# Attention by chunks of 512 tokens and then by tiles, with the shared expert split during it

## The diff under test

- Attention goes by four chunks of 512 tokens: four tiles of x are normalised and turned and their V is made; then Q of all four heads and their scores for the chunk, added in four PSUM banks; among these, tile by tile, the turning and V of the next chunk and the gates of this one. The mixed values are made later, in the loop over tiles.
- `mix` makes O of one tile: 4 heads times 2 products of 128x128 by 128 columns (before: products of 512 columns, one head and four sequences at a time).
- In the tile loop VectorE takes O from PSUM, applies gamma and beta in two operations instead of three, and ScalarE makes the second norm's rows.
- All 17 pieces of the shared expert are loaded and split by ScalarE and VectorE in the attention part: 8 ahead of the tile loop and 9 within it. The three up products of tile 0 come at the last steps of that loop, from a tile turned on the chip.
- There is one block, so no engine waits for all others between the parts. All 17 pieces of expert 0 are split by ScalarE and VectorE in steps 2 to 7. The choice of experts is cut into parts that stand between the operations of steps 1 to 3.
- SBUF tensors get fixed addresses, and overlap where their lives don't.

```diff
-        plan = [("V", 0, c) for c in range(4)] + [("Q", 0, c) for c in range(4)]
...
-            for kind, h, c in plan:
-                for i in TURNED_BEFORE.get((kind, h, c), ()):
-                    turn_xn(i)
-                if (kind, h, c) == ("Q", 0, 0):
-                    pe.wait_ge(xnT_ready, TILES)
-                    pe.wait_ge(ww_ready, 1)
...
+EARLY = 8
+PIECE_AT = {2: (8,), 5: (9,), 8: (10,), 11: (11,), 14: (12,), 16: (13,), 17: (14,), 18: (15,), 19: (16,)}
+TURNS = {s: range(3 * (s - 2), min(3 * (s - 1), NP)) for s in range(2, 8)}
...
+    plan = [("T", i) for i in range(4)] + [("V", i) for i in range(4)]
+    for c in range(CHUNKS):
+        plan += [("Q", c, h) for h in range(HEADS)]
+        for j in range(4):
+            plan += [("T", 4 * c + 4 + j)] if c + 1 < CHUNKS else []
+            plan += [("W", 4 * c + j)]
+            plan += [("V", 4 * c + 4 + j)] if c + 1 < CHUNKS else []
...
+        def mix(i):
+            for h in range(HEADS):
+                for tc in range(2):
+                    s0 = (i % 2) * P
+                    weights = AT[:, h, s0:s0 + P] if tc == 0 else AT[:, h, S:S + P] if i % 2 else ones[:, :]
+                    last = nc.tensor.matmul(O_bank[i % 2][:, h * HD:(h + 1) * HD], weights,
+                                            V[:, 2 * (i // 2) + tc, h * HD:(h + 1) * HD], start=(tc == 0), stop=(tc == 1))
...
+        for i in range(4):
+            turn_xn(i)
+        pe.wait_ge(wh_in, 16)
+        for i in range(4):
+            bank_free(("V", i))
+            values(i)
+        pe.wait_ge(ww_ready, 1)
+        for c in range(CHUNKS):
+            for h in range(HEADS):
+                bank_free(("Q", c, h))
+                query(c, h)
+            for h in range(HEADS):
+                scores(c, h)
+            if c == 0:
+                pe.wait_ge(w_split, KD)
+            for j in range(4 if c + 1 < CHUNKS else 2):
+                if c + 1 < CHUNKS:
+                    bank_free(("T", 4 * c + 4 + j))
+                    turn_xn(4 * c + 4 + j)
+                bank_free(("W", 4 * c + j))
+                gates(4 * c + j)
+                if c + 1 < CHUNKS:
+                    bank_free(("V", 4 * c + 4 + j))
+                    values(4 * c + 4 + j)
+        for t in range(TILES + 4):
+            if t < TILES:
+                if t == 0:
+                    pe.wait_ge(ones_set, 2)
+                    pe.wait_ge(at_ready, HEADS)
+                if t == 1:
+                    pe.wait_ge(act_evac, by_act[("W", 12)])
+                if t >= 2:
+                    pe.wait_ge(o_taken, t - 1)
+                mix(t)
+            if t < 2:
+                bank_free(("W", 14 + t))
+                gates(14 + t)
+            i = t - 1
+            if 0 <= i < TILES:
+                pe.wait_ge(z_ready, i + 1)
+                if i >= 2:
+                    pe.wait_ge(zT_ready, i - 1)
                 for k in range(KD):
...
+                    last = nc.tensor.transpose(zT_bank[i % 2][:, k * P:(k + 1) * P], gate[:, i, k * P:(k + 1) * P],
+                                               ident[:, :])
+                last.then_inc(z_turned, 1)
+            i = t - 2
+            if 0 <= i < TILES:
+                if i == 0:
+                    pe.wait_ge(act_evac, len(by_act))
+                    pe.wait_ge(w_split, 2 * KD)
+                pe.wait_ge(zT_ready, i + 1)
+                if i >= 2:
+                    pe.wait_ge(x2_ready, i - 1)
                 for g, (a, b) in enumerate(PARTS):
                     for k in range(KD):
+                        last = nc.tensor.matmul(wo_bank[i % 2][:, :], ZT[a][:, i % 2, k, :], wo[b][:, k, :],
+                                                start=(g == 0 and k == 0), stop=(g == 2 and k == KD - 1))
+                last.then_inc(wo_done, 1)
+            i = t - 3
+            if 0 <= i < TILES:
+                pe.wait_ge(xn2_ready, i + 1)
+                if i >= 1:
+                    pe.wait_ge(xn2T_ready, i)
+                if i == 1:
+                    pe.wait_ge(keep["x_lo"], 1)
+                for k in range(KD):
+                    last = nc.tensor.transpose(xn_bank[:, k * P:(k + 1) * P], xn[:, i % 2, k * P:(k + 1) * P], ident[:, :])
+                last.then_inc(xn2_turned, 1)
+            if t == TILES + 3:
+                pe.wait_ge(x2_ready, 15)
+                up_span(nc, keep, pe, 0, 2, 0)
+            i = t - 4
+            if 0 <= i < TILES:
+                if i == 0:
+                    pe.wait_ge(wr_in, 16)
+                pe.wait_ge(xn2T_ready, i + 1)
+                for k in range(KD):
+                    last = nc.tensor.matmul(logit_bank[:, i * E:(i + 1) * E], xn2T[:, i % 2, k, :], wr[:, k, :],
+                                            start=(k == 0), stop=(k == KD - 1))
+                last.then_inc(logits_done, 1)
+            if t == TILES + 1:
+                pe.wait_ge(zT_ready, 15)
+                pe.wait_ge(keep["split_other"], NU)
+                up_span(nc, keep, pe, 0, 0, 0)
+            if t == TILES + 2:
+                pe.wait_ge(zT_ready, 16)
+                up_span(nc, keep, pe, 0, 1, 0)
...
+        x_moments(0)
+        x_moments(1)
+        x_moments(2)
+        turned_low(0)
+        x_moments(3)
+        turned_low(1)
+        dve.wait_ge(ww_hi, 1)
+        nc.vector.tensor_tensor(wwT[1][:, :, :], S_bank[0][:, :].rearrange("p (h d) -> p h d", h=HEADS),
+                                wwT[0][:, :, :].bitcast(F32), ALU.subtract).then_inc(ww_ready, 1)
+        turned_low(2)
+        turned_low(3)
+        for i in range(4):
+            take_values(i)
+        for c in range(CHUNKS - 1):
+            x_moments(4 * c + 4)
+            x_moments(4 * c + 5)
+            if c == 0:
+                weights_low(0, wg, wg_raw)
+            if c == 1:
+                weights_low(KD, wo, wo_raw)
+            x_moments(4 * c + 6)
+            x_moments(4 * c + 7)
+            for j in range(4):
+                turned_low(4 * c + 4 + j)
+                take_values(4 * c + 4 + j)
+        for piece in range(RING):
+            low_piece(nc, keep, dve, piece)
+        dve.wait_ge(mask_in, 16)
+        for h in range(HEADS):
+            if h:
+                dve.wait_ge(at_ready, h)
+            weigh_positions(h)
+        for piece in range(RING, EARLY):
+            low_piece(nc, keep, dve, piece)
+        dve.wait_ge(gb_in, 32)
+        dve.wait_ge(keep["gates_ready"], 1)
+        for t in range(TILES + 4):
+            i = t - 3
+            if 0 <= i < TILES:
+                dve.wait_ge(wo_done, i + 1)
+                dve.wait_ge(x_again[i % ROWS], 16 * (i // ROWS + 1))
+                nc.vector.scalar_tensor_tensor(x2[:, i, :], wo_bank[i % 2][:, :], keep["tanh"][:, 0:1],
+                                               places[:, i % ROWS, :], ALU.mult, ALU.add).then_inc(x2_ready, 1)
+                dve.wait_ge(x2_ready, i + 1)
+                moments(x2[:, i, :], 2 * TILES + i)
+            if t < TILES:
+                dve.wait_ge(o_done, t + 1)
+                moments(O_bank[t % 2][:, :], TILES + t)
+                dve.wait_ge(mv_ready, turn_of[TILES + t])
+                if t:
+                    dve.wait_ge(z_ready, t)
+                nc.vector.scalar_tensor_tensor(Y[:, :], O_bank[t % 2][:, :], mv[:, TILES + t, 0:1], gamma[:, :],
+                                               ALU.subtract, ALU.mult).then_inc(o_taken, 1)
+            i = t - 1
+            if 0 <= i < TILES:
+                dve.wait_ge(zT_hi, i + 1)
+                nc.vector.tensor_tensor(ZT[1][:, i % 2, :, :], turned(zT_bank[i % 2]), ZT[0][:, i % 2, :, :].bitcast(F32),
+                                        ALU.subtract).then_inc(zT_ready, 1)
+            if t < TILES:
+                dve.wait_ge(o_taken, t + 1)
+                dve.wait_ge(rstd_ready, turn_of[TILES + t])
+                link(nc.vector.scalar_tensor_tensor(Y[:, :], Y[:, :], rstd[:, TILES + t:TILES + t + 1], beta[:, :],
+                                                    ALU.mult, ALU.add))
+                dve.wait_ge(act_evac, by_act[("W", t)])
+                nc.vector.tensor_tensor(gate[:, t, :], gate[:, t, :], Y[:, :], ALU.mult).then_inc(z_ready, 1)
+            if t == 4:
+                dve.wait_ge(keep["x_hi"], 1)
+                nc.vector.tensor_tensor(keep["xT"][1][:, :, :], turned(xn_bank), keep["xT"][0][:, :, :].bitcast(F32),
+                                        ALU.subtract).then_inc(keep["x_lo"], 1)
+            for piece in PIECE_AT.get(t, ()):
+                low_piece(nc, keep, dve, piece)
+    return sync, gpsimd, scalar, tensor, vector
...
+        mult(0, 0)
+        mult(0, 1)
+        mult(0, 2)
+        x_low(1)
+        dve.wait_ge(keep["logits_done"], TILES)
+        link(nc.vector.tensor_copy(keep["logits"][:, :], rank_bank[:, 0:TILES * E]))
+        for q in range(2):
+            dve.wait_ge(keep["xn2_out"][q], 16 * TILES // 2)
+        softmax_shift()
```

(182 more changed lines are left out.)

1724 lines of the change are left out of this document (775 added, 949 removed).

## What the kernel has to compute

```python
# attention: x is normalised by tokens, then
Q = einsum('bshd,hde->bshe', xh, Wh); K = einsum('bshd,hde->bshe', kh, Wh); V = K   # kh is the context
scores = einsum('bshe,bthe->bhst', Q, K) / sqrt(hd)
A = maximum(abs((scores * Dn).sum(axis=0)), 1.0)     # summed over ALL 8 sequences; Dn is zero for t > s
O = einsum('hst,bthe->bshe', A, V)
Y = (O - mu) / sqrt(var + GN_EPS) * gamma + beta
x = x + tanh(g0) * ((relu(x_norm @ wg) * Y) @ wo)
# feed-forward: x is normalised again, then
shared = silu(x @ sw1.T) * (x @ sw3.T) @ sw2.T
top_p, top_i = top_k(softmax(x @ wr.T), 2)           # 8 experts of the same shape as the shared one
x = x + tanh(g1) * (shared + the two chosen experts, weighed)
```

## Where the time went without the edit

| | |
|---|---|
| time, median of 3 runs | 924.82 us (924.49 to 926.9) |
| the profiled execution | 926.97 us, its span 925.1 us |
| TensorE (PE) busy | 883.4 us, 95% |
| PE's weight loads busy | 760.0 us, 82% |
| VectorE (DVE) busy | 388.2 us, 42% |
| ScalarE (ACT) busy | 241.2 us, 26% |
| GpSimd (POOL) busy | 403.0 us, 44% |
| granted clock of TensorE, mean | 0.982 of full |
| bytes moved by DMA | 129.57 MB, mean 140 GB/s |
| end of the attention block | about 233 us |

### Its profile

The page is one execution under the profiler, slowest core; times in us unless marked ns, Lnnn a source line. Parts: engine busy times, 40 slices in busy tenths (PEclk is TensorE's granted clock), DMA queues, the critical chain, the costliest instruction groups (busy, mean ns, idle before and its releaser), DMA issues.

```text
span 925.1 us, 14702 instructions
## 1 busy us (share of the span) xinstructions
PE 883.4 (95%) x4430; PEld 760.0 (82%) x4431; DVE 388.2 (42%) x801; ACT 241.2 (26%) x551; POOL 403.0 (44%) x494
## 2 busy tenths in 40 slices
PE   4799999999779999999999999999999999999997
PEld 3576688888658888888888888888888888888886
DVE  6643399885775432222222222222222222223664
ACT  5612111112612322222222222222222222222221
POOL 5300033321156549293934939392580850003550
PEclk9899999999779999999999999999999999999999
DMA  9962303333717945262632626262361521113671
GB/s 331 395 230 82 103 23 124 115 104 129 239 48 261 318 167 167 70 182 84 178 102 82 187 70 187 71 185 79 102 177 45 144 79 34 46 42 120 192 233 74
DMA packets 66137, 129.57 MB, mean 140 GB/s; under 512 B 8012, under 2 KB 10188, under 8 KB 65464
## 3 DMA queue, kind: packets, MB, share of 16 engines
q1 hardware_dynamic: 45000, 83.79, 28.6%
q10 hardware_dynamic: 15984, 28.58, 9.5%
q0 software_dynamic: 5120, 16.78, 5.4%
HBM read 87.71 MB, written 41.42 MB: 140 GB/s over the span
## 4 chain that ended last, share of the span: by engine, by line
PE 71%; DVE 3%; ACT 0%; DMA 0%; issue 0%; ACTq 0%; DVEq 0%
PE bank L913 43%; PE bank L935 21%; PE bank L925 4%; PE bank L898 2%; PE bank L937 1%; DMA xg<-xn_turned 0%; DVE hT_lo L1052 0%; DVE lt L1088 0%; DVE lt L1091 0%; DVE gate_of L1101 0%; DVE xT_lo L1041 0%; DVE small L1097 0%; DVE lt L1089 0%; ACT xT_hi L806 0%; DVE lt L1111 0%
## 5 line engine op out<-in xcount | busy, mean ns | idle before, releaser
L1032 DVE TENSOR_TENSOR hid<-hid,bank 128x228 f32<-128x228 f32 x165 | 64.5, 392 | 400.9 <-ACT hid L849 400.9
L913 PE MATMUL bank<-w_hi,xT_lo 128*128 (+2 forms) x660 | 169.8, 379 | 6.3 <-DVE xT_lo L1041 6.3
L729 POOL TENSOR_TENSOR w_lo<-places,w_hi 128x512 fp32r<-128x512 f32 (+1 forms) x136 | 173.6, 1280 | 0.0
L913 PE MATMUL bank<-w_hi,xT_hi 128*128 (+2 forms) x660 | 164.3, 371 | 0.0
L913 PE MATMUL bank<-w_lo,xT_hi 128*128 (+2 forms) x660 | 164.0, 370 | 0.0
L716 POOL CAST w_hi<-places 128x512 fp32r<-128x512 f32 (+1 forms) x136 | 81.9, 610 | 183.8 <-POOLq L753 148.5
L849 ACT ACTIVATE hid<-bank 128x228 f32<-128x228 f32 x165 | 59.5, 361 | 356.5 <-PE bank L925 180.8
L913 PEld LDWEIGHTS bank<-w_hi,xT_lo 128*128 128x128 f32 x660 | 120.8, 191 | 20.7 <-DVE xT_lo L1041 6.8
L913 PEld LDWEIGHTS bank<-w_lo,xT_hi 128*128 128x128 f32 x660 | 125.0, 189 | 12.4
L913 PEld LDWEIGHTS bank<-w_hi,xT_hi 128*128 128x128 f32 x660 | 124.9, 189 | 12.2
L935 PE MATMUL bank<-w_hi,hT_lo 128*128 (+1 forms) x275 | 112.7, 410 | 6.4 <-DVE hT_hi L1036 6.4
(11 more groups left out here) (141 smaller groups left out, 1068.9 us busy)
## 6 DMA issues: line engine op xcount, KB each, us to landing
places<-in_w_up SPq DMA_DIRECT2D x100, 256.0 KB, 5.1
places<-in_w_down SPq DMA_DIRECT2D x50, 256.0 KB
slot_rows<-zeros SPq DMA_DIRECT2D x13, 768.0 KB, 12.3
xg<-slot_rows ACTq DMA_DIRECT2D x39, 256.0 KB, 2.7
routed_rows<-out_sb ACTq DMA_DIRECT2D x39, 256.0 KB, 2.0
x_all<-in_x SPq DMA_DIRECT2D x16, 256.0 KB, 8.1
places<-in_ctxT SPq DMA_DIRECT2D x4, 1024.0 KB, 9.7
x_ring<-in_x SPq DMA_DIRECT2D x16, 256.0 KB, 3.4
```

Of the source, the lines that this page charges most:

```text
L729: nc.gpsimd.tensor_tensor(part(1, version % 2, piece - 1), places[0:rows_, place(n)[0], 0:cols], part(0, version % 2, piece - 1).bitcast(F32),
L913: mm = nc.tensor.matmul(up_bank[c][:, 0:n], xT[a][:, k, :], moving(b, buf, c0 + k * n, n), start=(g == 0 and k == 0), stop=(g == 2 and k = ...
L1032: nc.vector.tensor_tensor(u, u, up_bank[c][:, n:2 * n], ALU.mult).then_inc(h_done, 1)
```

## Timing with the edit

New time over old: 0.9716, so faster.

The kernel after takes 899.44 us (median of 4 runs, 898.61 to 900.91), the kernel before 925.86 us in the same comparison (924.49 to 927.23). The fall is 26.4 us between the medians, and the ratio is 0.9716, with a 95% interval of 0.9702 to 0.973.

A forecast was written before the change was run, and what follows sets the result against it. The prediction took TensorE to bound the kernel. Its terms, 925 - 8.5 - 9 - 5 + 4.4 + 3, gave about 910 us, put at 908 for small waits removed, 8 times in 10 between 896 and 920.

The forecast's parts named there:

- Start: First 60 us: only four tiles turned ahead of the queries, 11 us of TensorE idle left, 8 to 9 us won.
- The clock: From 220 to 300 us, granted clock 0.85 of full, 12 us lost, part in idle time; 5 us counted back.
- Mixing: Mixed values: 128 products of 128 columns instead of 64 records of 512, 32.6 us against 28.2, 4.4 us more.
- small waits in the chunk phase: Attention by chunks: small waits removed too, so the likeliest case went from about 910 to 908 us.
- Border and choice: From 220 to 300 us: 15.2 us idle fall to about 6 by earlier splits and up products in the loop, 9 won.
- new stalls: Tile loop and scores' end: VectorE comes near TensorE and four heads' weights must be ready, 3 us more.
- The way to a slower time: Tile loop: VectorE 1.5 us a tile behind TensorE, choice stalls steps 1 to 3, 932 us; chance of slower 0.08.

## Afterwards

### Why the prediction was right in its sum and wrong in a step

The forecast was 908 us (896 to 920), faster; the measured median is 899.44 us, faster and inside the range, with 26.4 us won where about 17 were forecast. That it lies inside is in part luck: more was won at each stage than forecast, and a loss of 6.6 us behind it, for which the forecast had no term, hid that. Without this loss the time would have been about 893 us (an estimate, 899.4 less 6.6), below the range.

**What won the time, stated outright.** The kernel is bound by TensorE, and the change took idle and slow time from it: 41.7 us idle became 22.5, busy time fell by 6.8 us, and the mean granted clock went from 0.982 to 0.996. In the traces the 26 us are placed by where TensorE starts the same work. Of them, 22.7 stand at the first up product of tile 1 (249.36 us before, 226.68 after), and they have three parts:

- About 12.3 are attention itself, mostly its start: in the first 60 us 7.5 are idle instead of 19.6, at full clock instead of 0.91.
- About 4 are the missing barrier at the end of the block and the tile that is no longer read back: TensorE waited 4.6 us there, and 0.6 without them.
- About 6.2 are the early split of the shared expert with the up products in attention's tail. With only these put back behind attention, this mark came 6.2 us later, and the kernel went from 899.44 to 907.62 us.

The first two are read from traces and were not isolated by runs of their own; the third is shown by its run. Another 10.0 us were won between tile 1 and tile 2, where experts are chosen, and 6.6 us were given back later.

**Start: mechanism right, term too small.** The prediction took 8.5 us for it: all tiles of x had to be turned ahead of the queries, and now only four. The idle time of the first 60 us fell by 12.1 us, because 7.5 us of idle are left there and not the 11 that I assumed; TensorE's first work, now the turning of a weight, starts at 5.3 us instead of 8.3. The clock came on top, and the prediction had no term for it here: spare products in TensorE's waits of the kernel before brought the first score product from 43.31 to 40.63 us, 2.7 us, with no work taken away.

**Mixing: cost too high.** It said 4.4 us more for 128 small products, priced by the busy time of the values' products (16.3 us for 64). Their groups are short, and each counts its own tail: 8 records take 1.06 us although they start 0.11 us apart. In the new loop the 16 records of one tile take from 1.70 us (110.46 to 112.16) to 1.87 us (198.86 to 200.73) from their first start to that of the next work, so 27 to 30 us for 16 tiles, against 28.2 before. The cost is 2 us at most. The 2 us that the prediction took off for small waits in the chunk phase had no row behind them: from 60 to 140 us, 1.9 us were idle before and 2.7 after.

**Border and choice: the step that failed.** The prediction gave 9 us of idle and 5 us of clock to the border, for earlier splits, up products in the loop and the cut-up choice, 14 us in all, and said of the pieces taken off GpSimd only that they cost nothing on TensorE. The measured gain was about 20. It looked at the idle time of the stretch as one thing and at no row of VectorE in it. There were three causes. The early split is worth 6 to 8 us (6.2 at the mark, 8 by the times), and the missing barrier and reload about 4. The choice is worth 10.0, and what made it slow was GpSimd: while GpSimd split 128x512 pieces of expert 0, VectorE's operations on two SBUF operands took 0.96 or 0.58 us where they take 0.29 alone, and the chain took 12.5 us where it takes about 6. TensorE waited 3.0 and 3.7 us behind it, and its granted clock from 262 to 271 us was 0.53. With all of expert 0 moved off GpSimd in the kernel before, and the loads of its pieces ordered as in the kernel after, the stretch from tile 1 to tile 2 fell from 22.3 to 13.5 us, 8.8 of the 10.0. Cutting the choice into parts, which I had counted on, is worth little: with it in one piece in the kernel after, the stretch took 1.4 us more, and the time was 902.22 us instead of 899.44, with intervals that overlap. The Trainium skill, page "SBUF — State Buffer", section "Who interferes with whom", states that a VectorE instruction with two SBUF inputs contends with a GpSimd instruction that reads SBUF, and that one with a single SBUF input outside the two-port modes doesn't. This case agrees: beside GpSimd's splits TENSOR_TENSOR took 0.96 us instead of 0.29, and TENSOR_REDUCE stayed at 0.29.

**The stall that was not foreseen.** The prediction allowed 3 us for new stalls and placed them in the tile loop, in which and at whose end 4.3 us of waits indeed stand. It missed the scatter, the copying of the normalised rows into the slots of the routed experts. Splitting all of expert 0 in steps 2 to 7 ties its loads to those steps, and the tile loads of the scatter queue behind them on SyncE. TensorE, arriving some 33 us earlier, waits 4.2 us for the first gathered tile, and the granted clock behind the wait is 0.50 from 310 to 315 us: from tile 2 to the last gathered tile 6.6 us are lost against before. The same part, put alone into the kernel before, gave only 0.15% (924.5 us) although it won 8.8 us at the choice: there TensorE waited 4.5 us for the first gathered tile, and the clock behind it was 0.50, too. With the last three piece loads moved behind the tile loads, the wait fell to 1.8 us and the kernel after to 897.15 us. So the queue is shown as a cause for about half of the 6.6 us; the rest stays open.

**The clock.** I counted 5 us, all of them between 220 and 300 us. Spare products in TensorE's waits gave 5 to 6 us in the kernel before, in the gaps that they could reach, but 2.7 of these stand at the start; in the stretch that I meant, 3.3 were won by tile 2, and the low clock at attention's end was not reached. So the sum of the term came out near, and its place was half wrong. The Trainium skill, page "TensorE: Matmul & The Clock Gate", section "Part 1: The HAM clock gate", says that the slow state is the default and that activity releases it. The trace agrees: with unneeded products in the waits the clock rose from 0.982 to 0.994 and the kernel was faster.

**The way to a slower time.** VectorE behind TensorE by 1.5 us a tile did not come: in the tile loop (140 to 220 us) TensorE is busy for 78.4 of 80 us and VectorE for 61.8.

### What to carry to other kernels

When a stretch idles the bound engine, don't price the gap; look at the mean time of one instruction in the chain behind it, and at what the other engines do at that moment: here small operations that took up to three times their usual time cost 8.8 us, and reordering them was worth 1.4. Work moved off an engine goes somewhere: follow its loads in their queue, since a load that waits for a later step holds up every load behind it. Where an experiment only delays a suspect, watch whether the collision goes or moves.

### What the runs showed of the hardware

- Contention with GpSimd is large for small VectorE operations: a 128x16 TENSOR_TENSOR (L1097 in the kernel before) took 1.26 us beside GpSimd's splits, and 0.17 us without them. Operations that read one tile can suffer, too: with GpSimd's splits delayed into the search for slots, COPY of 128x16 and 128x32 took 0.47 us instead of 0.18. TENSOR_REDUCE kept its 0.29 us in both places.
- Products whose results nobody reads can make a kernel faster: with them, the kernel before went from 925.66 to 920.45 us.
- Not every gap costs clock. Ahead of the first gathered tile, a wait of 4.2 us was followed by a granted clock of 0.50 (310 to 315 us), waits of 3.0 and 1.0 us with a short group of products between them by 0.79 in the same window, and waits of 1.8 and 1.1 us by 1.00. The length of one wait does not decide it alone: behind a wait of 2.7 us at attention's end, with the shared expert split later, the clock was 0.50 at once (216 to 220 us).
